# Router scores from raw sums, normalised rows written behind the ranking, and a separate instruction list for the last layer

## The diff under test

The router weights are replaced on the chip by centred ones: a 128 x 128 matrix (identity minus 1/128) is loaded with the other constants, TensorE multiplies it with the router once at the start and ScalarE copies the result back. Centred weights times a raw row give the logits of the row less its mean, so `turn.e` transposes the raw sum `x_in`, which waits for the addition alone, and `rank.e` multiplies the scores by 1/deviation in an instruction of its own. `normal.e00` moves behind `rank.e00` on VectorE; the first `send` of a half waits for it. The last layer leaves `layer_steps` and is written out in `TAIL` at tick 0, with orders of its own; the first three layers' lists on ScalarE and GpSimd change in some places too.

```
--- ORDERS (layers 0 to 2 now; TensorE and VectorE lose only their e steps)
 "ACT": """
-    head.t10- mix.t10- out.t10- soft.s00 rest.s00 head.s00 mix.s00 soft.s01 head.s01 rest.s01 mix.s01
+    head.t10- mix.t10- soft.s00 rest.s00 out.t10- head.s00 mix.s00 soft.s01 head.s01 rest.s01 mix.s01
...
-    soft.s11 head.s11 rest.s11 mix.s11 soft.t00 rest.t00 out.s10 head.t00 mix.t00 turn.t10 out.t00 part.t10
-    turn.s00+ values.t10 turn.e00 soft.t10 values.s00+ part.s00+ rest.t10
+    soft.s11 rest.s11 head.s11 mix.s11 soft.t00 rest.t00 out.s10 head.t00 mix.t00 turn.t10 out.t00 part.t10
+    values.t10 turn.s00+ soft.t10 rest.t10 values.s00+ part.s00+
 "POOL": """
-    ... project.t00 bias.f00 bias.s10 bias.f10 stats.t10 project.t10 stats.f00 stats.s00+ project.s00+ stats.e00
+    ... project.t00 bias.f00 bias.s10 stats.t10 project.t10 bias.f10 stats.f00 stats.s00+ project.s00+
--- TAIL (layer 3)
 "PE"
+    score.s00@0 head.t10-@0 mix.t10-@0 ... turn.t00@0 values.s10@0 values.t00@0 project.t00@0 score.s10@0
+    head.s10@0 score.s11@0 mix.s10@0 score.t00@0 head.s11@0 mix.s11@0 out.s10@0 head.t00@0 mix.t00@0
+    turn.t10@0 project.t10@0 out.t00@0 score.t10@0 turn.e00@0 logits.e00@0 head.t10@0 values.t10@0
+    place.e00@0 mix.t10@0 out.t10@0 turn.e10@0 logits.e10@1 place.e10@2
 "DVE"
+    ... out.s10@0 stats.t10@0 divide.t00@0 normal.t10@0 divide.t01@0 project.t10@0
+    out.t00@0 stats.f00@0 final.f00@0 stats.e00@0 soft.t10@0 rest.t10@0 rank.e00@0 normal.e00@0 place.e00@0
+    divide.t10@0 divide.t11@0 out.t10@0 stats.f10@0 final.f10@0 stats.e10@0 normal.e10@0 origin.e00@0
+    rank.e10@1 place.e10@2 origin.e10@21 merge.e00@47 merge.e10@47
 "ACT"
-    rank.e00@0 head.t10@0 mix.t10@0 out.t10@0 turn.e10@0 rank.e10@1
+    ... soft.t00@0 rest.t00@0 head.t00@0 mix.t00@0 turn.t10@0 out.t00@0 part.t10@0 turn.e00@0 soft.t10@0
+    rank.e00@0 head.t10@0 rest.t10@0 values.t10@0 mix.t10@0 out.t10@0 turn.e10@0 rank.e10@2
 "POOL"
-    send.e00@0 ... send.e05@0 stats.f10@0 send.e06@0 send.e07@0 stats.e10@0 send.e10@0 send.e11@3 ...
+    bias.s00@0 stats.f10-@0 bias.s10@0 stats.s10@0 ... bias.f00@0 bias.f10@0 stats.t10@0 project.t10@0
+    stats.f00@0 stats.e00@0 send.e00@0 ... send.e07@0 stats.f10@0 stats.e10@0 send.e10@0 send.e11@0 send.e12@3 ...
--- metaformer
+centre = at("centre", [P, P], 53760)          # loaded with the constants; "loaded" is now 16 * 10
 # GpSimd, first send of a half
     pool.wait_ge(placed, q.half + 1)
+    pool.wait_ge(nrm_ready, 2 * STEPS["normal", q.layer, E, q.half, 0].nth + 2)
 # ScalarE, ahead of its list
+act.wait_ge(rt_full, 1)
+nc.scalar.activation(rt[:, :], score[:, 0, 0:EXPERTS], ACT.Copy).then_inc(rt_ready, 1)
 # TensorE, ahead of its list
+nc.tensor.matmul(score[:, 0, 0:EXPERTS], centre[:, :], rt[:, :], start=True, stop=True).then_inc(rt_full, 1)
+pe.wait_ge(rt_ready, 1)
 # TensorE, turn
-    turned([routed[:, c, 0:P] for c in range(c0, c0 + 4)], q.turns + t)     # behind nrm_ready
+    pe.wait_ge(add_ready, q.half + 1)
+    turned([x_in[:, c, :] for c in range(c0, c0 + 4)], q.turns + t)
 # VectorE, rank
-    link(nc.vector.tensor_reduce(peak, logit, AX_X, ALU.max))
-    nc.vector.tensor_tensor(lg, logit, peak[:, :, None].broadcast_to(every),
-                            ALU.subtract).then_inc(small_free[logits % 2], 1)
+    dve.wait_ge(rstd_ready, stat.nth + 1)
+    nc.vector.tensor_tensor(lg, logit, rstd[:, stat.nth % 4, :, None].broadcast_to(every),
+                            ALU.mult).then_inc(small_free[logits % 2], 1)
     wait_read(dve, small_free, logits)
-    dve.sem_inc(lg_sub, 1)
+    link(nc.vector.tensor_reduce(peak, lg, AX_X, ALU.max))
+    nc.vector.tensor_tensor(lg, lg, peak[:, :, None].broadcast_to(every), ALU.subtract).then_inc(lg_sub, 1)
```

More of the change, by code:

```diff
@@ L104 @@
         score.t00 mix.s11 out.s10 head.t00 mix.t00 turn.t10 project.t10 out.t00 score.t10 values.t10 turn.s00+
-        project.s00+ values.s00+ turn.e00
+        project.s00+ values.s00+
     """,
@@ L128 @@
     "PE": """
-        logits.e00@0 place.e00@0 head.t10@0 mix.t10@0 out.t10@0 turn.e10@0 logits.e10@1 place.e10@2
+        score.s00@0 head.t10-@0 mix.t10-@0 score.s01@0 out.t10-@0 head.s00@0 mix.s00@0 head.s01@0 mix.s01@0
+        out.s00@0 turn.s10@0 project.s10@0 turn.t00@0 values.s10@0 values.t00@0 project.t00@0 score.s10@0
+        head.s10@0 score.s11@0 mix.s10@0 score.t00@0 head.s11@0 mix.s11@0 out.s10@0 head.t00@0 mix.t00@0
+        turn.t10@0 project.t10@0 out.t00@0 score.t10@0 turn.e00@0 logits.e00@0 head.t10@0 values.t10@0
@@ L130 @@
+        place.e00@0 mix.t10@0 out.t10@0 turn.e10@0 logits.e10@1 place.e10@2
     """,
     "DVE": """
-        rank.e00@0 place.e00@0 divide.t10@0 divide.t11@0 out.t10@0 stats.f10@0 final.f10@0 stats.e10@0
-        normal.e10@0 origin.e00@0 rank.e10@1 place.e10@2 origin.e10@20 merge.e00@47 merge.e10@47
+        soft.s00@0 rest.s00@0 divide.t10-@0 divide.t11-@0 soft.s01@0 rest.s01@0 out.t10-@0 stats.f10-@0
+        divide.s00@0 final.f10-@0 stats.s10@0 divide.s01@0 normal.s10@0 out.s00@0 stats.t00@0 normal.t00@0
@@ new lines @@
+        project.s10@0 project.t00@0 soft.s10@0 rest.s10@0 soft.s11@0 rest.s11@0 divide.s10@0 soft.t00@0
+        rest.t00@0 divide.s11@0 out.s10@0 stats.t10@0 divide.t00@0 normal.t10@0 divide.t01@0 project.t10@0
+        out.t00@0 stats.f00@0 final.f00@0 stats.e00@0 soft.t10@0 rest.t10@0 rank.e00@0 normal.e00@0 place.e00@0
+        divide.t10@0 divide.t11@0 out.t10@0 stats.f10@0 final.f10@0 stats.e10@0 normal.e10@0 origin.e00@0
+        rank.e10@1 place.e10@2 origin.e10@21 merge.e00@47 merge.e10@47
@@ L134 @@
     """,
     "ACT": """
-        rank.e00@0 head.t10@0 mix.t10@0 out.t10@0 turn.e10@0 rank.e10@1
+        head.t10-@0 mix.t10-@0 soft.s00@0 rest.s00@0 out.t10-@0 head.s00@0 soft.s01@0 mix.s00@0 head.s01@0
+        rest.s01@0 mix.s01@0 out.s00@0 turn.s10@0 turn.t00@0 values.s10@0 part.s10@0 values.t00@0 part.t00@0
+        soft.s10@0 rest.s10@0 head.s10@0 mix.s10@0 soft.s11@0 rest.s11@0 head.s11@0 mix.s11@0 out.s10@0
+        soft.t00@0 rest.t00@0 head.t00@0 mix.t00@0 turn.t10@0 out.t00@0 part.t10@0 turn.e00@0 soft.t10@0
@@ L137 @@
+        rank.e00@0 head.t10@0 rest.t10@0 values.t10@0 mix.t10@0 out.t10@0 turn.e10@0 rank.e10@2
     """,
     "POOL": """
-        send.e00@0 send.e01@0 send.e02@0 send.e03@0 send.e04@0 send.e05@0 stats.f10@0 send.e06@0 send.e07@0
-        stats.e10@0 send.e10@0 send.e11@3 send.e12@3 send.e13@3 send.e14@3 send.e15@3 send.e16@3 send.e17@3
+        bias.s00@0 stats.f10-@0 bias.s10@0 stats.s10@0 stats.t00@0 project.s10@0 project.t00@0 bias.f00@0
+        bias.f10@0 stats.t10@0 project.t10@0 stats.f00@0 stats.e00@0 send.e00@0 send.e01@0 send.e02@0 send.e03@0
@@ L141 @@
+        send.e04@0 send.e05@0 send.e06@0 send.e07@0 stats.f10@0 stats.e10@0 send.e10@0 send.e11@0 send.e12@3
+        send.e13@3 send.e14@3 send.e15@3 send.e16@3 send.e17@3
     """,
@@ L153, in layer_steps @@
     keys = [key_of(word, n) for word in ORDERS[engine].split()]
-    return [key for key in keys if 0 <= key[1] < DEPTH and (key[2] != E or key[1] == DEPTH - 1)]
+    return [key for key in keys if key[1] >= 0]
 def tail_steps(engine):
@@ L174, in all_steps @@
     return [key for key in first_steps if key[0] in TAKES[engine]] + [
-        key for n in range(DEPTH) for key in layer_steps(n, engine)] + tail_steps(engine)
+        key for n in range(DEPTH - 1) for key in layer_steps(n, engine)] + tail_steps(engine)
 USES = {"project": (4, 0, 0, 0), "values": (0, 0, 0, 2), "score": (0, 1, 0, 0), "turn": (0, 0, 2, 0),
@@ L228, in metaformer @@
 def metaformer(nc, x, w_s, w_t, vec_in, rope_s, rope_t, headmask, ident_in, pairmask,
[L229 removed]
+               router, centre_in, w1, w2, route_const, triangle, slots_init, out):
     ctx = ExitStack()
```

24 lines of the change are left out of this document (14 added, 10 removed).

## What the kernel has to compute

```
def conv_ref(x, ...):                       # x normalised over its features first
    for i in range(4):                      # four layers
        x_s = attention(layernorm(x), over 64 positions)     # "spatial", 8 heads of 16
        x_t = attention(layernorm(x + x_s), over 16 times)    # "temporal"
        x = layernorm(x_s + x_t) * gain + bias + x
    return x

t = x + conv_ref(normalised x)              # the raw sum, one row per token
u = (t - mean(t)) / sqrt(var(t) + 1e-5)     # no gain, no bias
logits = u @ Wr                             # 128 x 8 router
probs = softmax(logits); w, idx = top_k(probs, 2)
out = t + sum over the two experts e of  w_e * gelu(u @ W1[e]) @ W2[e]
```

## The kernel as it stood

| | |
|---|---|
| three runs | 720.98 us median (718.01 to 722.47) |
| profiled execution | 720.79 us, span of its instructions 719.0 us, mean granted TensorE clock 0.829 |
| busy: TensorE / VectorE / ScalarE / GpSimd | 506.9 (71%) / 520.2 (72%) / 282.7 (39%) / 252.0 (35%) us |
| chain that ended last | VectorE 40%, TensorE 34%, issue 12%, GpSimd 5%, ScalarE 5%, DMA 2% |

### Its profile

How to read it: one execution, slowest core, us unless ns; L and a number is a source line. 1 busy time by engine, 2 the same in 40 slices (tenths; PEclk the granted TensorE clock), 3 DMA queues, 4 the chain that set the end, 5 groups by cost and what they waited for, 6 DMA issues and landing times.

```text
span 719.0 us, 20553 instructions
## 1 busy us (share of the span) xinstructions
PE 506.9 (71%) x8574; PEld 407.7 (57%) x8574; DVE 520.2 (72%) x1484; ACT 282.7 (39%) x436; POOL 252.0 (35%) x197
## 2 busy tenths in 40 slices
PE   0587586678778667877696776776866535898992
PEld 0374564547547545564475446645645524898992
DVE  6869857979896678798956887998479754544444
ACT  0452742174365232653643246436424313333430
POOL 6413502340162221402702313145023072477652
PEclk9889889679985895699768869997898585899996
DMA  3000008400000100000001000000000013033314
GB/s 118 1 2 1 2 3 294 146 2 16 1 2 3 32 1 3 2 16 1 2 3 30 3 2 2 17 1 2 3 2 3 1 45 102 28 91 102 107 34 136
DMA packets 17134, 24.53 MB, mean 34 GB/s; under 512 B 2546, under 2 KB 11892, under 8 KB 16980
## 3 DMA queue, kind: packets, MB, share of 16 engines
q1 hardware_dynamic: 14548, 18.04, 8.0%
q0 software_dynamic: 2496, 5.18, 2.1%
HBM read 16.99 MB, written 9.33 MB: 37 GB/s over the span
## 4 chain that ended last, share of the span: by engine, by line
DVE 40%; PE 34%; issue 12%; POOL 5%; ACT 5%; DMA 2%; DVEq 0%; SPq 0%; POOLq 0%; ACTq 0%
PE turn L612 8%; PE small L722 6%; DVE stats L846 5%; PE score L692 5%; DVE rope L952 5%; DVE rope L942 5%; PE score L812 5%; PE small L824 5%; DVE prob L973 3%; DVE top L971 3%; PE score L667 3%; POOL rstd L450 3%; DVE x_res L923 2%; DVE x_nrm L894 2%; DVE mv L877 2%
## 5 line engine op out<-in xcount | busy, mean ns | idle before, releaser
L562 ACT ACTIVATE probT<-turn 128x512 f32<-128x512 f32 x96 | 53.8, 595 | 112.0 <-PE turn L612 111.8
L450 POOL TENSOR_TENSOR rstd<-veps,mhalf 128x8 f32<-128x8 f32 x28 | 46.4, 1656 | 145.6 <-DVE veps L881 145.1
L971 DVE TENSOR_REDUCE top<-score 128x16 f32<-128x1024 f32 (+1 forms) x48 | 58.5, 1220 | 41.4 <-PE score L692 41.3
L692 PE MATMUL score<-kE,qT 32*32 32x64 f32 (+1 forms) x3072 | 66.5, 291 | 28.2 <-POOL kR L461 12.1
L461 POOL TENSOR_TENSOR kR<-rope,rope 128x512 f32<-128x512 f32 x32 | 43.8, 1369 | 117.5 <-DVE rope L942 117.5
L692 PEld LDWEIGHTS score<-kE,qT 32*32 32x32 f32 (+1 forms) x3072 | 56.6, 140 | 42.4 <-issue 28.9
L612 PE MATMUL turn<-ident,prob 128*128 128x128 f32 x384 | 69.9, 342 | 14.1 <-ACT prob L556 13.7
L480 POOL TENSOR_TENSOR x_bias<-x_res,vec 128x1024 f32<-128x1024 f32 x16 | 37.4, 2351 | 108.1 <-DVE x_mid L999 108.1
L612 PEld LDWEIGHTS turn<-ident,prob 128*128 128x128 f32 x384 | 56.3, 177 | 19.3 <-ACT prob L556 16.6
L973 DVE TENSOR_TENSOR prob<-score,top 128x1024 f32<-128x1024 f32 x48 | 58.8, 1224 | 1.6
L549 ACT ACTIVATE kE<-kR,hmask 128x512 f32<-128x512 f32 x64 | 42.0, 713 | 40.2 <-POOL kR L461 40.1
(11 more groups left out here) (114 smaller groups left out, 962.7 us busy)
## 6 DMA issues: line engine op xcount, KB each, us to landing
w_all<-in_w SPq DMA_DIRECT2D x2, 2048.0 KB, 19.9
dispatched<-in_slots_init SPq DMA_DIRECT2D x2, 1518.0 KB, 9.9
slots<-dispatched SPq DMA_DIRECT2D x6, 396.0 KB, 4.5
pairs<-answers SPq DMA_DIRECT2D x8, 256.0 KB, 3.8
ws<-in_w_s SPq DMA_DIRECT2D x4, 257.0 KB, 2.8
wt<-in_w_t SPq DMA_DIRECT2D x4, 257.0 KB, 2.6
x_in<-in_x SPq DMA_DIRECT2D x2, 512.0 KB, 4.4
vec<-in_vec_in SPq DMA_DIRECT2D x4, 256.0 KB, 3.8
```

The source lines that it names most:

```text
L450: nc.gpsimd.tensor_tensor(rstd[:, q.nth % 4, :], veps[:, q.nth % 4, :], mhalf[:, :], ALU.pow).then_inc(rstd_ready, 1)
L562: nc.scalar.activation(probT[:, q.nth % 2, 2 * k:2 * k + 2, 2 * h:2 * h + 2, :].rearrange("p k g n -> p k (g n)"), turn[:, u % 2, :].rearr ...
L692: last = nc.tensor.matmul(score[b * n:(b + 1) * n, g, c * 2 * n:(c + 1) * 2 * n], qT[rows, tok:tok + n], kE[rows, :, tok:tok + n], start=q ...
L971: nc.vector.tensor_reduce(tops, mine, AX_X, ALU.max).then_inc(top_ready, 1)
```

## Measured

Run time went down by 0.54%.

The changed kernel took 717.61 us (median of 20 runs, 712.58 to 724.68), the kernel before 721.2 in the runs beside it; the ratio is 0.9946, with a 95% interval of [0.9923, 0.9969]. The ratio leaves out the one slow run, that of 724.68. The changed kernel is faster by 3.6 us, half a per cent: less than the 1% that the forecast took for telling, but the interval here reaches only 0.2% to either side. Its profiled execution took 717.14, with a span of 715.3 instead of 719.0.

A forecast was written before the change was run, and what follows sets the result against it. No engine is full; a chain of short steps and waits across engines bounds the time. -1.1 - 1.7 - 2.0 + 0.4 + 0.2 = -4.2 from 720.79 gives 716.6 us; 8-in-10 range 713.0 to 720.6.

The forecast's parts named there:

- Start: Kernel start: the added router copy on ScalarE pulls the table load into idle time before the first transposes; -1.1 us.
- Ends of the layers: Three layer ends: ScalarE's new list does exponential and value copies earlier, winning VectorE's waits of 0.71, 0.71 and 0.27; -1.7 us.
- x_bias: GpSimd's bias sum moves behind the rotary sums, so epsilon takes 0.17 instead of 0.83 in three layers; -2.0 us.
- Rival (d): Slower: the moved bias sum holds VectorE's second sum of projections and old value in three layers; 723.6 us, 5%.
- Last layer: Last layer: a divide now stands ahead of the normalised rows on VectorE, so their transposes end later; +0.4 us.
- First half: First half of the experts: ranking begins 4.5 us earlier, first send at 571.5 instead of 574.36.
- Rival (b): Early first half lost: placing waits for a bank freed by ScalarE's value copies, now behind the ranking's exponential; 719.4 us, 14%.
- Second half: Second half of the experts: power behind 16 sends; logits 3.0 earlier, but the exponential waits behind tick 1's Gelu; +0.2 us.
- Rival (c): The list moves win nothing because other work ends the same waits; only start and tail count; 720.3 us, 10%.
- Rival (a): Second half's ranking also early, placing 2.9 earlier than forecast, or layers give 1 us each more; 713.7 us, together 16%.

The follow-up runs named there:

- the lists alone: The kernel before with only the new orders of layers 0 to 2 on ScalarE and GpSimd, all else old; ratio 0.9955 [0.9936, 0.9975].
- exp ahead: The changed kernel with one step of ScalarE's list put back: the second ranking's exponential ahead of tick 1's Gelu; ratio 0.9931 [0.9905, 0.9956].

## Afterwards

### Why the prediction was right, and where it was not

The time (717.6 for 716.6), the range and the sign came out, and the sends of half 1 started 3.45 earlier than 618.79, between the 2 and the 6 that the forecast named. The parts, in the order of its sum:

- **Start, -1.1.** The load moved as told. VectorE's shift at 47 us is 1.15, of which 0.21 is x landing earlier: 0.94 won locally. From VectorE's first epsilon to its fourth took 39.68 to 41.20 in the nine kernels with the new start (mean 40.54) and 40.74 to 41.70 in the five without (mean 41.33), so 0.8 is the better figure. That it reaches the end isn't shown.
- **Ends of the layers, -1.7: the step that failed.** I wrote that the last boundary has the same pattern. It has not: the last layer's own list put TensorE's scores ahead of the transposes. Two ends won 0.75 each (8.47 to 7.72), the third lost 0.64 (mean 8.68 in six kernels against 8.04 in three), in sum -0.9 for -1.7. The test that I named, TensorE's wait before `mix.t10`, was a poor one: in the second end it reads 1.25 after, because TensorE had done the scores before it in 1.62 instead of 1.95. The divide's distance from the last rotary sum is the row to use.
- **x_bias, -2.0.** Measured -1.84 in this trace and -2.85 in the mean of ten kernels, by the mechanism of the earlier trace rows: the epsilon is 0.17 in three layers, and still 0.82 in the last, where the list is unchanged. Rival (d) fell: VectorE's sum took 0.68 beside `x_bias`. The Trainium skill, page SBUF — State Buffer, section "SBUF: two separate sides", says that the port pair that VectorE and GpSimd share is locked for a whole instruction by whichever starts first, a GpSimd instruction or a VectorE one in a 2-port mode or with two SBUF inputs. The epsilon of 0.83 that ends with the bias sum, and is 0.17 once that is gone, agrees, if that addition runs in a 2-port mode; no trace shows its mode.
- **Last layer, +0.4.** Measured +0.6 (-3.42 at the first divide, -2.83 at the projection's sum), by the same steps.
- **First half.** Chosen mask 4.50 earlier for 4.5, first send 3.3 for 2.9. Rival (b) was half right: TensorE did wait 2.04 for the bank, but beside the normalised rows, where it cost nothing.
- **Second half, +0.2.** Sixteen sends did stand ahead of the power, 1.45 later than before for 2.4 forecast (the first send was earlier, and 16 sends took 20.35, not 20.8). The turn came 4.0 earlier for 3.0, and the exponential ended 2.21 behind tick 1's scores for about 2.2, 0.6 earlier than before. At the end that is -0.87 between the two traces, but about -0.1 between the means of the kernels with either tail (165.79 in five, 165.69 in two), for +0.2: mechanism right, and the size too as far as the traces tell.
- Rival (c) fell with the lists alone (0.9955 [0.9936, 0.9975]). Rival (a) did not come, but its reason was sound: with ScalarE's order put right ("exp ahead") the second half's first send and the end are 3.0 earlier, for the 2.9 I gave it, and with the logits and the power moved too it is worth 8.1.

The misses that the traces show are +0.8 at the layer ends and +0.2 in layer 3; against them stand the bias sum, which won up to 1.6 more than forecast, and a tail known to about 1 us. That the total is 1 us off and not 2 is in part luck.

### What to carry to other kernels

An input that is ready earlier is worth only what the lists of all engines let through: walk it through each engine's list to the step that sets the end, and move every step that stands in front, because two moves that brought 0.3 and 0.2 each alone brought 5.1 together. When a stage gets its own copy of a list, compare it with the shared one step by step, also at its first entries. And where single executions differ by more than the effect, take lengths between close events, and look at every kernel that shares the stretch before you believe a difference between two traces.

### What the runs showed of the hardware

The same first 550 us, instruction for instruction, took up to 4.8 us more or less; one stretch of 6 us in which TensorE was granted 1.2 instead of 2.4 GHz is part of it, and how much of the rest is the clock isn't shown. The stretch from the raw sum to the end had a lower mean granted clock in all eight kernels with raw scores (0.78 to 0.82) than in the six with normalised rows (0.82 to 0.83). An addition of 0.17 on VectorE took 0.83 while GpSimd summed 128x1024 beside it, and ended with that sum. A table load took 1.28 and the next ScalarE instruction began 0.02 behind it, at 605.70 as at 8.94; in "exp ahead" the load ran before an exponential whose scores came only 2.09 after it, and there it cost nothing.
